# Mixer of a recurrent layer with a routed feed-forward part: scores and solved chunks laid out by 32-token chunks, and another order on four engines

**Trace summary.** How to read it: one execution, slowest core, us unless ns; L and a number is a source line. 1 busy time by engine, 2 the same in 40 slices (tenths; PEclk the granted TensorE clock), 3 DMA queues, 4 the chain that set the end, 5 groups by cost and what they waited for, 6 DMA issues and landing times. The chain is left out here.

```text
span 5775.8 us, 251562 instructions
## 1 busy us (share of the span) xinstructions
PE 5259.2 (91%) x113736; PEld 4407.2 (76%) x113736; DVE 4204.0 (73%) x9420; ACT 2201.8 (38%) x4251; POOL 1796.5 (31%) x1348
## 2 busy tenths in 40 slices
PE   6899989989999899999899998994699999999999
PEld 5777777777777777777777777773588888888887
DVE  6788887788887788877788887784655665654632
ACT  3444444444444444444444444441122122122121
POOL 1222222222222222222222222222354364363351
PEclk9999999999999999999999999997799999999999
DMA  1000000001000000000010000002032131131220
GB/s 63 23 20 20 24 18 20 23 19 26 19 20 24 19 20 24 19 24 20 18 26 19 22 22 18 22 17 76 22 97 61 52 97 61 59 97 54 74 82 22
DMA packets 142721, 211.06 MB, mean 37 GB/s; under 512 B 27088, under 2 KB 93776, under 8 KB 141136
## 3 DMA queue, kind: packets, MB, share of 16 engines
q1 hardware_dynamic: 126288, 144.39, 8.7%
q0 software_dynamic: 15360, 50.48, 3.0%
HBM read 144.08 MB, written 50.72 MB: 34 GB/s over the span
## 5 line engine op out<-in xcount | busy, mean ns | idle before, releaser
L392 DVE COPY_PREDICATED time_raw<-time_known,w_bank 128x96 f32<-128x96 int32 (+6 forms) x3072 | 816.9, 274 | 226.8 <-PE w_bank L1043 140.9
L909 POOL TENSOR_TENSOR time_grow<-time_eye,time_grow 128x512 f32<-128x512 f32 x256 | 371.8, 1452 | 1142.1 <-DVE time_grow L418 1142.1
L1028 PE MATMUL w_bank<-time_ew,time_grow 32*32 32x64 f32 x32768 | 404.8, 219 | 160.0 <-issue 143.6
L1028 PEld LDWEIGHTS w_bank<-time_ew,time_grow 32*32 32x32 f32 x32768 | 351.1, 104 | 198.8 <-issue 155.9
L2118 PE MATMUL moe_bank<-moe_w,moe_hid 128*128 128x256 f32 x2048 | 451.9, 380 | 0.0
L2118 PEld LDWEIGHTS moe_bank<-moe_w,moe_hid 128*128 128x128 f32 x2048 | 386.3, 190 | 51.0
L1043 PE MATMUL w_bank<-time_keys,time_queries_u 32*32 32x160 f32 x8192 | 365.5, 311 | 36.4 <-issue 26.8
L661 ACT COPY time_ew<-w_bank 128x1024 f32<-128x1024 f32 x192 | 194.0, 1010 | 469.8 <-DVE time_grow L418 469.4
L2084 PE MATMUL moe_bank<-moe_hT,moe_w 128*128 128x256 f32 x1536 | 362.0, 385 | 1.7 <-ACT moe_hT L1925 1.7
L1043 PE MATMUL w_bank<-time_keys,time_queries_y 32*32 32x160 f32 x8192 | 329.5, 297 | 17.7 <-DVE time_mixed L507 15.9
L2118 PE MATMUL moe_bank<-moe_w_t,moe_hid 128*128 128x256 f32 x1536 | 341.8, 380 | 0.0
(11 more groups left out here) (267 smaller groups left out, 11608.5 us busy)
## 6 DMA issues: line engine op xcount, KB each, us to landing
moe_w<-in_w SPq DMA_DIRECT2D x64, 512.0 KB, 5.4
moe_w<-in_w SPq DMA_DIRECT2D x32, 1024.0 KB, 5.6
mid_xn<-time_xn_rows SPq DMA_DIRECT2D x128, 129.0 KB, 2.6
time_x_rows<-in_x SPq DMA_DIRECT2D x128, 128.0 KB, 2.7
time_base<-in_x SPq DMA_DIRECT2D x128, 128.0 KB, 3.1
mid_acc<-time_mixed SPq DMA_DIRECT2D x128, 128.0 KB, 2.4
mid_scores<-time_rated SPq DMA_DIRECT2D x128, 2.0 KB, 1.7
moe_b<-in_b SPq DMA_DIRECT2D x8, 256.0 KB, 4.8
```

Source lines behind the costliest of these rows:

```text
L392: e.copy_predicated(by_raw[:, "uy".index(q), n0:n1, :, 0:8 * j + 8], known[:, "uy".index(q), :, :, mine].to_broadcast([P, n1 - n0, 2, 8 * ...
L909: e.tensor_tensor(chunks(grow), every_unit(wt["eye2"]), chunks(grow), ALU.subtract).then_inc(pool.sem, pool.step(f"C.b{k}"))
L1028: mm = e.matmul(both_banks[to, n * 2 * N + taken.start:n * 2 * N + taken.stop], by[rows, blk(n)], got["ew"][rows, n * 2 * N + taken.start: ...
```

**Timings so far.**

- time, median of 3: 5767.18 us (5766.0 to 5783.6)
- span of the profiled execution: 5775.8 us
- PE busy: 5259.2 us (91%)
- PEld (weight loads) busy: 4407.2 us (76%)
- DVE busy: 4204.0 us (73%)
- ACT busy: 2201.8 us (38%)
- POOL busy: 1796.5 us (31%)

**Task.**

```python
xrg, xwa, xk, xv = x[None] + xx[None] * (time_maa + deltas)
r = xrg @ receptance.T
g = jnp.tanh(xrg @ gate_w1.T) @ gate_w2.T
k = xk @ key_w.T
v = xv @ value.T
...
def step(S, inp):
    r_, w_, k_, v_, kk_, b_ = inp
    sab = jnp.einsum('bhvk,bhk->bhv', S, kk_)
    S = S * jnp.exp(w_)[:, :, None, :] + sab[..., None] * b_[:, :, None, :] + v_[..., None] * k_[:, :, None, :]
    y = jnp.einsum('bhvk,bhk->bhv', S, r_)
    return (S, y)
...
out = (yn + bonus).reshape(B, T, C) * g
return out @ output.T
```

**Patch.** The new kernel keeps the amount of score, inverse and solve work and lays it out in another way. Scores of u and y go together: six groups in place of twelve, each over a pair of PSUM banks (u in one bank, y in the other), and each of the four masked copies of a group covers twice as much. The output strip of a score matmul is now the chunk and not the head: consecutive matmuls read strip h for u and strip h + 2 for y, with the output strips 0 to 3 in turn. The last inverse stage brings the heads back; the products with v, with the solved rows, and the solve itself go between chunk strips and head strips. The three transposes of v, kT and bT leave VectorE: TensorE does them as twelve 128x128 transposes, with copies on ScalarE before (kT, bT) and after (v, kT, bT). The value product is computed as four matmuls of 512 columns with the tokens as stationary operand, in place of sixteen of 128. All four engines have another order: the lerps first, then all masks in one run. The lists of steps, and the code that follows them, show it.

```diff
-UNITS = [(0, 3), (3, 6), (6, 9), (9, 12), (12, 14), (14, 16)]
+GROUPS = [slice(0, 12, 4), slice(1, 12, 4), slice(2, 12, 4), slice(3, 12, 4), slice(12, 14), slice(14, 16)]
+LANES = 256
+PAIR = (0, 1, 0, 0, 1, 0)
+MIXES = (2, 1, 0, 3)
...
-        psum = [ctx.enter_context(nc.psum_tensor(f"w_bank{i}", [P, 512], F32)) for i in range(6)]
+        psum = [ctx.enter_context(nc.psum_tensor(f"w_bank{i}", [P, 512], F32)) for i in range(2)]
+        mid_banks = ctx.enter_context(nc.psum_tensor("w_bank25", [P, 2048], F32))
+        psum += [mid_banks[:, i * 512:(i + 1) * 512] for i in range(4)]
+        score_banks = mid_banks[:, 1024:2048]
+        solved_banks = mid_banks[:, :].rearrange("p (h s) -> p h s", h=HG)[:, :, 0:G * N]
...
+        inverse_banks = inv_bank.rearrange("p (k s) -> p k s", k=2)[:, :, 0:SU * N]
+        inverse_at = lambda row, g: (row % 2) * SU + (row // 2) * G + g
+        other_pair = lambda h: (h + 2) % HG
+        swapped = lambda t: bass.AP(tensor=t, offset=2 * N, ap=[[U * N, P], [P, G], [-2 * N, 2], [1, 2 * N]])
+        in_pairs = lambda a: a.rearrange("p (g a t) -> p g a t", g=G, a=2)
...
         DVE_STEPS = (
-            "A.xx A.xxx0 A.xxx1 A.xxx2 A.xxx3 C.t1 A.rated B.kb3 B.kk3 B.kb2 B.kk2 B.kb1 B.kk1 B.kb0 B.kk0 N.stats N.mv "
-            "A.lerp00 A.lerp01 A.lerp02 A.lerp03 A.xf0 C.t2 D.normed A.lerp10 A.lerp11 A.lerp12 A.lerp13 A.xf1 B.bonus C.t4 "
-            "D.bonus D.gated A.lerp20 A.lerp21 A.lerp22 A.lerp23 A.xf2 C.uk B.u0.0 B.u0.1 B.u0.2 B.u0.3 C.t8 B.u1.0 B.u1.1 "
-            "B.u1.2 B.u1.3 C.yb C.yk A.lerp30 A.lerp31 A.lerp32 A.lerp33 A.xf3 B.u2.0 B.u2.1 B.u2.2 B.u2.3 B.vT B.kT B.bT "
-            "B.u3.0 B.u3.1 B.u3.2 B.u3.3 N.shift N.var1 N.var2 B.u4.0 B.u4.1 B.u4.2 B.u4.3 B.u5.0 B.u5.1 B.u5.2 B.u5.3 B.ub "
-            "A.min B.y0.0 B.y0.1 B.y0.2 B.y0.3 B.y1.0 B.y1.1 B.y1.2 B.y1.3 C.z0 B.y2.0 B.y2.1 B.y2.2 B.y2.3 B.y3.0 B.y3.1 "
-            "B.y3.2 B.y3.3 A.scan A.wmk A.g1 A.p2 A.fk A.kkn D.acc C.rows0 C.shrunk0 C.state0 A.dq B.y5.0 B.y5.1 B.y5.2 "
-            "B.y5.3 B.y4.0 B.y4.1 B.y4.2 B.y4.3 C.z1 A.dk3 A.dk2 A.dk1 A.dk0 A.b A.k2 C.rows1 C.shrunk1 C.state1").split()
+            "C.t1 N.stats N.mv A.xx A.xxx0 A.xxx1 A.xxx2 A.xxx3 A.rated B.kb3 B.kk3 C.t2 C.uk D.normed A.lerp20 A.lerp21 "
+            "A.lerp22 A.lerp23 A.xf2 A.lerp10 A.lerp11 A.lerp12 A.lerp13 A.xf1 C.t4 A.lerp00 A.lerp01 A.lerp02 A.lerp03 "
+            "A.xf0 A.lerp30 A.lerp31 A.lerp32 A.lerp33 A.xf3 C.t8 C.yb B.kb2 B.kk2 C.yk B.kb1 B.kk1 B.kb0 B.kk0 D.bonus "
+            "D.gated B.bonus B.s0.0 B.s0.1 B.s0.2 B.s0.3 B.s1.0 B.s1.1 B.s1.2 B.s1.3 N.shift N.var1 N.var2 B.s2.0 B.s2.1 "
+            "B.s2.2 B.s2.3 A.min B.s3.0 B.s3.1 B.s3.2 B.s3.3 B.s4.0 B.s4.1 B.s4.2 B.s4.3 C.z0 B.s5.0 B.s5.1 B.s5.2 B.s5.3 "
+            "A.scan B.ub A.kkn C.rows0 C.shrunk0 C.state0 A.dq A.dk3 A.dk2 A.dk1 A.dk0 C.z1 D.acc A.wmk A.g1 A.p2 A.fk "
+            "C.rows1 C.shrunk1 C.state1 A.k2 A.b").split()
         ACT_STEPS = (
-            "A.carried A.x A.x_tile D.squares C.S1 A.mix B.v D.lnv N.lnv D.rstd N.rstd C.S2 D.affine0 D.affine1 D.affine2 "
-            "D.affine3 C.S4 A.hid_g A.hid_w A.hid_a C.S8 A.hid_kkk A.hid_mk C.S16 A.k A.exp_z A.tail A.tna A.tnma A.thmk "
-            "A.sq N.xn B.e0 B.decay_end B.shrink A.lp A.lns N.ln2 C.u0 A.rs N.rs2 C.y0 A.decayed A.eq C.u1 A.ek3 A.ek012 "
-            "A.r C.y1").split()
+            "A.carried A.x A.x_tile D.squares C.S1 D.lnv A.mix D.rstd C.S2 B.kT0 N.lnv B.e0 B.decay_end B.shrink C.S4 "
+            "A.hid_kkk A.hid_mk N.rstd B.bT0 B.vT D.affine0 D.affine1 D.affine2 D.affine3 B.kT A.hid_w A.hid_a C.S8 A.k "
+            "B.v A.tna A.tnma A.thmk C.S16 A.sq A.exp_z A.tail A.lns N.xn N.ln2 A.lp A.rs B.bT C.u0 C.y0 A.eq A.ek3 "
+            "A.ek012 A.hid_g C.u1 A.decayed C.y1 A.r N.rs2").split()
         POOL_STEPS = (
-            "B.rk B.qu C.b1 C.b2 C.b4 C.faded0 C.b8 B.qy B.e1 B.us A.lt C.faded1 B.ys").split()
+            "C.b1 C.faded0 C.b2 C.b4 B.qu B.qy C.b8 B.rk B.us A.lt B.e1 C.faded1 B.ys").split()
         PE_STEPS = (
-            "A.x C.S1 A.scored D.centre A.mix B.value D.var A.delta C.S2 D.gate A.gate1 B.bonus C.S4 A.low_wa B.u0 B.u1 "
-            "C.S8 A.low_k C.S16 B.u2 A.key B.u3 A.decay B.u4 B.u5 A.low2 B.y0 B.y1 A.sums C.z0 B.y2 B.y3 C.u0 C.y0 D.out "
-            "B.y5 B.y4 C.z1 C.u1 A.recept C.y1").split()
+            "A.x C.S1 D.centre A.scored D.var C.S2 A.mix A.delta B.value C.S4 A.low_k A.low_wa B.kT C.S8 A.key C.S16a "
+            "B.vch D.gate C.S16 A.low2 B.bonus B.s0 A.decay B.s1 B.s2 C.v0 A.sums B.s3 B.s4a B.s4 B.s5a C.z0 B.s5 B.bT "
+            "C.u0 D.out C.y0 A.gate1 C.v1 C.z1 C.u1 A.recept C.y1").split()
...
-            def mask_scores(q, m):
-
-                n0, n1 = UNITS[m]
+            def mask_scores(m):
+
+                mine_ = range(U)[GROUPS[m]]
                 if Cs and m == 0:
                     e.wait_ge(pe.sem, pe["C.S1"])
-                    e.wait_ge(dve.sem, dve["C.uk" if q == "u" else "C.yk"])
-                e.wait_ge(pe.sem, pe[f"B.{q}{m}"])
-                got_ = BANK[f"{q}{m}"][:, 0:(n1 - n0) * 2 * KEYS].rearrange("p (n s k) -> p n s k", s=2, k=KEYS)
+                    e.wait_ge(dve.sem, dve["C.yk"])
+                e.wait_ge(pe.sem, pe[f"B.s{m}"])
+                got_ = by_score(m)[:, :, 0:len(mine_) * KEYS].rearrange("p i (m k) -> p i m k", k=KEYS)
                 for j in range(BLOCKS):
                     if j:
-                        e.wait_ge(dve.sem, dve[f"B.{q}{m}.{j - 1}"])
+                        e.wait_ge(dve.sem, dve[f"B.s{m}.{j - 1}"])
                     mine = slice(key_at(j), key_at(j + 1))
                     e.copy_predicated(
-                        by_raw[:, "uy".index(q), n0:n1, :, 0:8 * j + 8],
-                        known[:, "uy".index(q), :, :, mine].to_broadcast([P, n1 - n0, 2, 8 * j + 8]),
-                        got_[:, :, :, mine]).then_inc(dve.sem, dve.step(f"B.{q}{m}.{j}"))
+                        by_raw[:, :, GROUPS[m], 0:8 * j + 8],
+                        known[:, :, :, mine].to_broadcast([P, 4, len(mine_), 8 * j + 8]),
+                        got_[:, :, :, mine]).then_inc(dve.sem, dve.step(f"B.s{m}.{j}"))
...
+                    if name == "uk":
+                        e.transpose(col(turned[name]), raw_of(i)).then_inc(dve.sem, dve.step(f"C.{name}"))
+                    else:
+                        e.transpose(in_pairs(turned[name])[:, :, ::-1], in_pairs(raw_of(i))).then_inc(
+                            dve.sem, dve.step(f"C.{name}"))
...
-            def turn_keys():
-                if c_was:
-                    e.wait_ge(pe.old, pe.ago("C.y1"))
-                e.wait_ge(act.sem, act["B.v"])
-                e.transpose(col(out["vT"]), col(v)).then_inc(dve.sem, dve.step("B.vT"))
-                e.wait_ge(dve.sem, dve["B.kk3"])
-                e.transpose(chunks(out["kT"]), key_units(1, 3)).then_inc(dve.sem, dve.step("B.kT"))
-                e.transpose(chunks(out["bT"]), key_units(0, 3)).then_inc(dve.sem, dve.step("B.bT"))
...
             def value_arrived():
-                if "B.vT" in dve.was:
-                    e.wait_ge(dve.old, dve.ago("B.vT"))
+                if "C.y1" in pe.was:
+                    e.wait_ge(pe.old, pe.ago("C.y1"))
                 e.wait_ge(pe.sem, pe["B.value"])
-                e.copy(col(v), col(BANK["value"])).then_inc(act.sem, act.step("B.v"))
+                e.copy(col(out["vT"]), col(BANK["value"])).then_inc(act.sem, act.step("B.vT"))
+
+            def value_turned():
+                if "B.bonus" in dve.was:
+                    e.wait_ge(dve.old, dve.ago("B.bonus"))
+                e.wait_ge(pe.sem, pe["B.vch"])
+                e.copy(col(v), col(BANK["vch"])).then_inc(act.sem, act.step("B.v"))
+
+            def close_keys(name, s):
+                if "B." + name in pe.was:
+                    e.wait_ge(pe.old, pe.ago("B." + name))
+                e.wait_ge(dve.sem, dve["B.kk3" if s else "B.kb3"])
+                e.copy(chunks(close[name]), key_units(s, 3)).then_inc(act.sem, act.step(f"B.{name}0"))
+
+            def keys_turned(name):
+                if "C.y1" in pe.was:
+                    e.wait_ge(pe.old, pe.ago("C.y1"))
+                e.wait_ge(pe.sem, pe["B." + name])
+                e.copy(col(out[name]), col(BANK[name])).then_inc(act.sem, act.step("B." + name))
...
-                taken = {1: slice(0, N), 16: slice(N, 2 * N)}.get(k, slice(0, 2 * N))
+                taken = slice(0, N if k == 1 else 2 * N)
                 by = raw_of(0) if k == 1 else grow
-                for i in range(half * HALF_U // 2, (half + 1) * HALF_U // 2):
-                    for n in (i, i + HALF_U):
-                        turned_in = TURN * (n // HALF_U) * (k in (4, 16))
-                        turned_out = TURN * (n // HALF_U) * (k in (2, 8))
-                        for h in range(HG):
-                            rows, to = head((h + turned_in) % HG), head((h + turned_out) % HG)
```

(230 more changed lines are left out.)

266 lines of the change are left out of this document (125 added, 141 removed).

**After the run.** Faster: a run takes 5.7% less time than it did.

The new kernel takes 5440.76 us, median of 4 runs (5430.35 to 5459.36), beside 5766.59 us of the old one (4 runs): ratio 0.9429, 95% interval 0.9398 to 0.9459, or 326 us less. The profiled execution has a span of 5428.5 us, 347 us less than before.

A forecast was written before the change was run, and what follows sets the result against it. The prediction took TensorE to bound the mixer stage. Transposes +2.0, holes -2.0 and scores -3.5 summed to -3.5 us a turn, over 64 turns -225 us, giving 5540 us (range 5340 to 5800 us).

The forecast's parts named there:

- main term: Mixer scores, 256 records a turn: cycling over eight tiles in two strips gives 20 ns a record, -3.5 us a turn.
- VectorE's relief lies mostly off the path: Mixer, VectorE: fewer transposes (2.1 us a turn) and masked copies (3.6 us) count only through TensorE's waits.
- The size of the relief: VectorE a turn: 2.1 us of transposes of v, kT, bT and 3.6 us from half of 48 masked copies.
- The holes in the inverse stages are waits for VectorE, GpSimd and ScalarE: TensorE's inverse: two holes, 1.77 and 2.01 us, are waits the new order serves sooner, about -2.0 us a turn.
- The transposes on TensorE: TensorE gains twelve transposes, three times the 0.66 us of four: +2.0 us a turn.
- The strongest way to the other side: Scores: a row strip streams one matmul at a time, 68 ns a record, +8.7 us a turn, about 6300 us; slower 0.22.

**Why the prediction was right, and where its steps were off.**

The prediction was 5540 us (5340 to 5800), a gain of 225 us; measured were 5440.8 us and 326 us. Direction and main term hold, the forecast gain is two thirds of what came, and two steps were wrong in their reasons. That the time fell inside the range owes something to the range's width.

**The main cause is the pace of the score matmuls.** TensorE bounds the mixer, and the new layout lets it work on eight 32x32 tiles at once in place of four: a score record costs 17 ns and not 34, and the scores take 6.46 us of a turn and not 10.86 (a turn is the work on one tile of 128 tokens; there are 64). With u and y read from one row strip, which leaves four tiles and the amount of work as it was, the scores took 11.28 us a turn and the new kernel 5816.6 us, 376 us more and 0.7% above the old one. So without the pace nothing was left of the gain. About 280 of the 376 us are the pace (64 times 4.4 us, an estimate from the turns of the old and the new kernel); the rest came with a mean clock of 0.93 in place of 0.99, whose fall no run explains.

**The size of that term** was put at -3.5 us a turn, from an estimate of 20 ns a record. It is -4.4 us, at 17 ns a record, half of the 34 ns on four tiles. The estimate leaned on the inverse stages at 11.6 ns a record, which is the whole time of 128 records with the start and the end of the group in it, beside 34 ns, which is the growth from 16 to 48 records. Taken alike, from 52 records in 0.74 us to 128 in 1.48, an inverse record costs 9.7 ns.

**"VectorE's relief lies mostly off the path"** is right for the old kernel and wrong for the new one. Relieved of 4.0 us a turn (the first masked copy of each group left out, the three transposes put on ScalarE as copies), the old kernel stayed where it was (ratio 0.9993, 0.9976 to 1.001). But with 3.1 us a turn of VectorE work put back into the new kernel (masked copies split in two, three transposes that nobody reads) it took 5658 us, 217 us more. The masks there run nearly one behind the other, TensorE fills the banks faster than VectorE empties them, and each group waits for a bank: 22.4 us in 500 in place of 1.6. The two losses, 376 and 217 us, add up to more than the gain of 326, so the parts are not to be added: the relief lets the faster scores through in the new kernel, and brought nothing by itself in the old one. The order and the banks belong to it too. In the old kernel with nearly its old order, faster scores in pairs of groups cost about 100 us (ratio 1.0174), and with VectorE relieved as well there was no gain (1.0014), while TensorE's busy time had fallen to 52.2 us a turn; its idle time had risen to 8.4 us. Those pairs need two banks free at once, which the new kernel's order allows for; how much the order and how much the banks do for it was not tried apart.

**The size of the relief** was put at 5.7 us a turn (2.1 of transposes, 3.6 of copies); these two brought 5.3 us, nearly as forecast, but VectorE's busy time fell by only 2.3 us, from 49.94 to 47.63. Other instructions grew: a subtraction of 128x512 took 1254 ns in place of 693. In the traces it runs beside a GpSimd instruction in the new order and with GpSimd idle in the old one; no run moved GpSimd's work alone, so the reason is argued from that timing. More than half of the relief was lost again in this way.

**"The holes in the inverse stages are waits for VectorE, GpSimd and ScalarE"** is wrong. They fall into the middle of a stage, after 76 of 128 records for instance, where the program has no wait at all, and the profile names none ("issue"). With VectorE relieved the hole of 1.77 us was still there, the same 76 records into the stage. TensorE's waits with no releaser between 1000 and 3000 us (total, times, longest), the largest line of the old kernel and the two largest of the new one:

```profile
PE w_bank L1028 <- issue: 83.7, 57, 2.5
```

```profile
PE w_bank L1164 <- issue: 33.8, 30, 1.5
PE w_bank L1063 <- issue: 32.3, 43, 1.6
```

L1028 and L1063 are the inverse; there the holes shrank. But new ones stand in the products with the solved rows (L1164), again in the middle of 64 records. All holes without a releaser together went from 3.4 to 2.3 us a turn, and TensorE's whole idle time fell by 1.4 us, against the 2.0 forecast: near in size, for another reason. What makes the holes stays open. The larger of the two DMA queues that the profile calls "instruction" moved 14.79 MB in 903 packets in the old kernel; whether it has to do with the holes, no run tested.

**The transposes on TensorE** were put at +2.0 us a turn and cost 1.9.

**Missing from the sum** were the product with v (-1.0 us a turn: eight tiles here too), the solved rows (-0.35), the clock, and the output product and the inverse (+0.6 together). The value product with four wide matmuls brought only 0.1 us. In the old kernel a hole of 2.01 us in the second half of the inverse was followed by about 4 us at a granted clock of 0.50 to 0.66, and 16 records of the key product then took 3.35 us, where 16 others took 2.05:

```profile
2029.12 3.35 PE L995 MATMUL w_bank<-time_xf,time_key_w 128*128 128x128 f32 x16
...
2034.49 2.05 PE L995 MATMUL w_bank<-time_xf,time_key_w 128*128 128x128 f32 x16
```

The mean clock in the mixer rose from 0.97 to 0.99, and the key and gate products, with the same matmuls as before, fell by 0.7 us a turn. So 5.8 us a turn came and not 3.5: 0.9 more from the scores, 2.0 more from the other groups on TensorE, 0.6 less from the holes.

**The strongest way to the other side**, that a row strip streams one matmul at a time (6300 us), is refuted: with four tiles of one strip the pace was 34 ns a record, a quarter of the 0.14 us that one tile needs. The Trainium skill, page "TensorEngine Tiling (Array Packing)", section "Key Properties", says that different tiles can load weights and multiply in parallel; the traces agree, with 34 ns on four tiles and 17 ns on eight.

**What to carry to other kernels.**

For small matmuls on TensorE, count the distinct 32x32 tiles that neighbouring matmuls use, not their row strips: a second set of four tiles halved the time of a record here (34 to 17 ns), and the scores took 6.4 to 6.5 us a turn with eight tiles in two strips as in four. Here VectorE, about 80% busy and off the path, moved onto it when TensorE got faster: look at the stage in which the two hand banks to each other, and relieve the second engine in the same change. Read its busy time after the change as well, since a new order can lengthen instructions that nobody touched (693 to 1254 ns here). Test a part of a change by taking it out of the new kernel as well as by putting it alone into the old one; here 3.1 us a turn of VectorE's work cost 217 us when put back into the new kernel, and 4.0 us taken out of the old one brought nothing.

**What the runs showed of the hardware.**

**Row strips run ahead of each other.** With the u scores of a group (24 records) written ahead of its y scores, from another row strip, y began after 12 u records and both ran side by side, four records of each every 0.14 us. So the order within a group mattered little (7.2 us of scores a turn against 6.5); fewer tiles did (11.3). The Trainium skill, page "TensorE: Matmul & The Clock Gate", section "The mechanism", has matmuls start and end in program order; here the measurement says otherwise for records on different row strips, y at 2039.12 us ahead of the u records at 2039.23.

**Four row strips share a PSUM bank at full pace.** The old scores of four strips went into one bank, at 34 ns a record, no slower than four tiles of one strip over two banks. The page "TensorEngine Tiling (Array Packing)" of the Trainium skill, section "Restrictions and Gotchas", says that different row tiles cannot access the same bank simultaneously; no such cost shows in this trace where they write different partitions of it.

**VectorE and GpSimd side by side.** In the old kernel the subtraction of 128x512 began at 2006.16 us with GpSimd idle and took 0.69 us. In the new one, with a GpSimd instruction from 1993.67 to 1994.94 and the next from 1994.89 to 1995.96:

```profile
1994.23 1.25 DVE L569 TENSOR_TENSOR time_xx<-time_x 128x512 f32<-128x512 f32 x1
```

**A short idle time can cost twice.** In the old kernel (stretches of 2 us: busy times, and the granted clock third from the end):

```profile
2024.00:2026.00 2.00, 1.65 (x132) 1.43 (x127) 1.88 (x5) 0.00 (x0) 0.31 (x1) 1.00 0.03 8
2026.00:2028.00 2.00, 0.34 (x9) 0.25 (x9) 0.95 (x3) 0.00 (x0) 0.00 (x0) 1.00 0.01 4
2028.00:2030.00 2.00, 2.00 (x13) 2.00 (x14) 1.86 (x6) 1.19 (x3) 1.16 (x1) 0.66 0.04 8
2030.00:2032.00 2.00, 2.00 (x11) 2.00 (x11) 2.00 (x6) 0.35 (x1) 1.26 (x2) 0.50 0.00 0
```

TensorE, at 2.4 GHz before, was busy for 0.34 of 2 us, and ran at 1.2 GHz (0.50) in what followed. A wait of 2.10 us in the new kernel with VectorE's load put back had 8 us at half clock behind it. Not every hole does this: one of 1.77 us in the same turn of the old kernel, with TensorE busy for 0.47 of 2 us, and one of 0.71 us in the new kernel left the clock at 1.00, and in the run with one row strip the clock fell to 0.93 on average although TensorE idled for only 2.75 us a turn; what brought it down there stays open.
